# Fusion layer: order of tangent and high part in the last image, and the store of the shared rows as one transfer

## The diff under test

In the last image, the loop on ScalarE issues the tangent of chunk c + 1 ahead of the high part of chunk c; before, the high part of c came first. The 68 shared rows of a quad are stored by one transfer of 68 rows to a strided target (4 images x 17 rows), where four transfers of 17 rows were issued; the counts of the semaphore that follows them change with it. This second edit is in every quad, sixteen in all; the first is in the last image alone.

```diff
@@ SyncE
-            sp.sem_inc(stored_rem, 16 * QUAD)
+            sp.sem_inc(stored_rem, 16)
...
             def store_rem(quad):
                 after(finished_rem, quad + 1)
-                for i in range(QUAD):
-                    sp.dma_start(out_rows[bass.ds((QUAD * quad + i) * tokens + MAIN, REM), :],
-                                 res_rem[REM * i:REM * (i + 1), :]).then_inc(stored_rem, 16)
+                sp.dma_start(out[bass.ds(QUAD * quad, QUAD), MAIN:tokens, :], res_rem).then_inc(stored_rem, 16)
...
-            sp.wait_ge(stored_rem, 16 * QUAD * (quads + 1))
+            sp.wait_ge(stored_rem, 16 * (quads + 1))
@@ ScalarE, after the last slot
-            for c in range(HC):
-                tanh(images - 1, c, FF_WIDE, LAST[2 * c % len(LAST)])
-                hidden_hi(images - 1, 1, c, FF_WIDE)
+            for c in range(HC + 1):
+                if c < HC:
+                    tanh(images - 1, c, FF_WIDE, LAST[2 * c % len(LAST)])
+                if c > 0:
+                    hidden_hi(images - 1, 1, c - 1, FF_WIDE)
@@ VectorE, finish_rem
-                dve.wait_ge(stored_rem, 16 * QUAD * (quad + 1))
+                dve.wait_ge(stored_rem, 16 * (quad + 1))
```

## The computation

```python
h = tok(x, W_embed, b_embed, pos_embed)          # (64, 196, 256)
h = concatenate([h, txt], axis=1)                # (64, 273, 256)
h = h + attn(layernorm(h), Wq, Wk, Wv)           # y / norm(y), y = attended + x
z = layernorm(h)
gate, up = z @ wg.T, z @ wu.T                    # hidden 768, weights int / 127
h = h + (silu(gate) * up) @ wd.T
```

## Where the time went without the edit

| what | before |
|---|---|
| profiled execution | 1577.55 us |
| its span | 1575.6 us |
| TensorE busy | 1535.7 us (97%) |
| VectorE busy | 1139.0 us (72%) |
| ScalarE busy | 958.3 us (61%) |
| GpSimd busy | 799.3 us (51%) |
| first matmul of the last image's products starts | 1554.65 us |
| SyncE's wait for the last stores | 3.7 us |
| longest matmul groups, mean per matmul of 256 columns | 283 to 310 ns |

### One profiled run, no edit

One profiled execution on the slowest core, in us unless ns is written; L12 is line 12 of the kernel. 1 busy time (PEld: TensorE's weight loads), 2 busy tenths in 40 slices (PEclk: granted clock), 3 DMA queues, 4 the chain that ended last, 5 costly groups with the idle time before them and its releaser, 6 DMA issues.

```text
span 1575.6 us, 40362 instructions
## 1 busy us (share of the span) xinstructions
PE 1535.7 (97%) x12075; PEld 1506.2 (96%) x12075; DVE 1139.0 (72%) x3048; ACT 958.3 (61%) x2751; POOL 799.3 (51%) x1574
## 2 busy tenths in 40 slices
PE   7799999999999999999999999999999999999987
PEld 7799999999999999999999999999999999999986
DVE  4677777777767777777777767777777777767774
ACT  5566665666656666665666656666665666656553
POOL 2256455455455456454455455456454465455453
PEclk9999999999999999999999999999999999999999
DMA  6112102121111211102121111211102121111100
GB/s 178 44 51 51 43 22 59 50 59 45 43 33 41 62 50 49 40 24 59 50 59 46 41 36 41 62 50 49 39 25 60 50 59 46 38 39 43 30 19 16
DMA packets 44274, 74.78 MB, mean 47 GB/s; under 512 B 7091, under 2 KB 41207, under 8 KB 41631
## 3 DMA queue, kind: packets, MB, share of 16 engines
q1 hardware_dynamic: 44234, 74.28, 18.0%
HBM read 47.85 MB, written 17.89 MB: 42 GB/s over the span
## 4 chain that ended last, share of the span: by engine, by line
PE 85%; DVE 5%; ACT 5%; issue 3%; POOL 0%; DMA 0%; DVEq 0%; SPq 0%; ACTq 0%; POOLq 0%
PE attention L646 13%; PE attention L647 13%; PE attention L648 12%; PE feed_forward L824 11%; PE feed_forward L825 10%; PE transposing L651 8%; PE feed_forward L856 6%; PE feed_forward L859 6%; PE transposing L707 3%; ACT z_norm L1165 2%; ACT patches_T_hi L1118 1%; PE attention L802 1%; DVE y L1468 1%; DVE x_T L1422 1%; DVE feed_forward_parts L1550 1%
## 5 line engine op out<-in xcount | busy, mean ns | idle before, releaser
L560 POOL TENSOR_TENSOR hid_T_lo<-feed_forward_parts,hid_T_hi 128x256 fp32r<-128x256 f32 (+1 forms) x384 | 295.8, 778 | 96.2 <-ACT hid_T_hi L1118 91.4
L1550 DVE TENSOR_TENSOR feed_forward_parts<-feed_forward_parts,feed_forward 128x256 f32<-128x256 f32 (+1 forms) x378 | 162.5, 430 | 91.6 <-PE feed_forward L825 79.8
L824 PE MATMUL feed_forward<-z_T_hi,w_up_T_hi 128*128 128x256 f32 (+1 forms) x756 | 220.6, 310 | 0.0
L824 PE MATMUL feed_forward<-z_T_hi,w_gate_T_hi 128*128 128x256 f32 (+1 forms) x756 | 213.9, 301 | 0.0
L1541 DVE SCALAR_TENSOR_TENSOR feed_forward_parts<-feed_forward_parts,feed_forward 128x256 f32<-128x256 f32 (+1 forms) x378 | 163.6, 433 | 66.7 <-ACT feed_forward_parts L1204 63.0
L856 PE MATMUL feed_forward<-w_down_T_hi,hid_T_hi 128*128 128x256 f32 (+1 forms) x846 | 208.7, 287 | 1.7 <-POOL hid_T_lo L560 1.7
L859 PE MATMUL feed_forward<-w_down_T_hi,hid_T_lo 128*128 128x256 f32 (+1 forms) x846 | 205.6, 283 | 0.0
L500 POOL TENSOR_TENSOR minus_mean<-mean_var,minus_one 128x2 f32<-128x2 f32 (+1 forms) x128 | 24.9, 194 | 356.0 <-DVE mean_var L1503 324.3
L825 PE MATMUL feed_forward<-z_T_lo,w_up_T_hi 128*128 128x256 f32 (+1 forms) x756 | 203.7, 288 | 0.0
L825 PE MATMUL feed_forward<-z_T_lo,w_gate_T_hi 128*128 128x256 f32 (+1 forms) x756 | 203.6, 288 | 0.0
L1118 ACT ACTIVATE hid_T_hi<-feed_forward_parts 128x256 fp32r<-128x256 f32 (+1 forms) x384 | 164.5, 428 | 64.3 <-DVE feed_forward_parts L1550 64.3
(11 more groups left out here) (201 smaller groups left out, 4854.5 us busy)
## 6 DMA issues: line engine op xcount, KB each, us to landing
raw_pixels<-in_x SPq DMA_DIRECT2D x31, 1176.0 KB
out_h<-result SPq DMA_DIRECT2D x64, 256.0 KB, 2.1
x_rem_stacked<-x_split_rem_hi SPq DMA_DIRECT2D x128, 32.0 KB, 1.9
h<-in_txt SPq DMA_DIRECT2D x64, 60.0 KB, 1.8
x_rem_stacked<-x_split_rem_lo SPq DMA_DIRECT2D x64, 32.0 KB, 1.9
raw_pixels<-in_x SPq DMA_DIRECT2D x2, 588.0 KB
h_rem_next<-in_txt SPq DMA_DIRECT2D x64, 17.0 KB
result<-x_norm_rem_next SPq DMA_DIRECT2D x16, 68.0 KB
```

The source lines that it names most:

```text
L560: nc.gpsimd.tensor_tensor(hidT[1][:, c, 0:ff_cols], hid[HID(m_par, c)][:, 0:ff_cols], hidT[0][:, c, 0:ff_cols].bitcast(F32), ALU.subtract) ...
L824: nc.tensor.matmul(dst, weights[0], right[0], start=start, stop=False)
L1550: nc.vector.tensor_tensor(hid[HID(m_par, c)][:, 0:ff_cols], ga[c % 2][:, 0:ff_cols], (bank or fb[(2 * c + 1) % 3])[:, 0:ff_cols], ALU.mult ...
```

## Forecast, written ahead of the run

TensorE is busy 97% of the span, but the last 21 us were taken as bound by a ring of 1.89 us per chunk, then slow stores. 1577.6 - 2.7 (order) - 2.2 (stores) = 1572.7 us, range 1570.9 to 1574.9.

## On the chip

New time over old: 0.9977, so close to no change.

The kernel after took a median of 1576.31 us in 17 runs (1572.83 to 1580.36); the kernel before, run in turn with it, 1579.98 us in 17 runs (1577.6 to 1583.94). The ratio is 0.9977 with a 95% interval of 0.9970 to 0.9984, that is 2.5 to 4.7 us less. The direction was right; the time lies above the range of 1570.9 to 1574.9 us. Two more sets of runs of the kernel before, made beside the experiments, had medians of 1580.16 us (21 runs) and 1580.11 us (15 runs), so the three first runs, with a median of 1577.6 us, had been at the low end of its spread.

What follows compares the result with a forecast made beforehand.

Steps and rivals of the forecast that it cites:

- The ring on ScalarE: Last 21 us: high part, next chunk's tangent, VectorE products, high part again, 1.89 us per chunk; tangent first saves 2.7 us.
- The clock in that stretch: Last image's 48 product matmuls: eight per chunk priced at 0.15 us each, about 1.2 us per chunk.
- The time to start from: Whole kernel: the forecast gains of 2.7 and 2.2 us were subtracted from 1577.6 us.
- The store: Kernel's end: one 68-row transfer for four of 17 rows, 1.5 to 2.5 us less, 2.2 taken.
- The body: Ahead of the last image: order kept, and fifteen earlier stores leave the path untouched, no time gained or lost.
- the rival: Body: fifteen stores each hold back a text load and TensorE 0.3 us, 4.5 in all; 1579.4 us; no separate chance.

## Looking back

### Why the prediction had the direction and the sizes, but not the time

**The main cause of the gain.** The kernel gets faster at its very end by two separate pieces. With TensorE at the full clock, the stretch from the first product of the last image to its first result falls from 14.0 to 11.26 us, since the tangent of a chunk no longer stands behind the high part of the one before; and the stretch from that result to the end falls from 6.93 to 4.67 us, since the 68 shared rows go out as one transfer. The measured gain is 3.7 us (interval 2.5 to 4.7).

**The ring on ScalarE: right.** The prediction read 1.89 us per chunk from the rows, took the high part out of the ring and found TensorE's matmuls to be the next limit, 2.7 us in all. In the trace of the changed kernel, a chunk takes 1.18 us and the tangent waits for matmuls. With extra matmuls that kept the clock up, 14.00 us of the old order stood against 11.26 of the new: 2.7 us.

**The clock in that stretch: the step that failed for the gain.** The sum priced all 48 product matmuls at 0.15 us, as the one trace of before showed them. In the profiled run of the changed kernel TensorE came to them at a granted clock of 0.50 (1.2 of 2.4 GHz), after a stretch in which it was busy 1.70 of 3 us, and the first 17 or 18 started 0.27 us apart: 18 x 0.12 = 2.2 us, which is the difference between its 13.44 us from the first product to the first result and the 11.26 at the full clock. The old order hides most of this, as its ring leaves TensorE slack: with sixteen extra copies on VectorE that kept TensorE idle for 7 us and let it start the products at the half clock, it took 14.97 us, 0.95 more. So the new order has moved the limit from the ring onto TensorE, and with it the exposure to TensorE's clock. The order is worth 2.7 us where both have the full clock, 1.6 where both start at the half clock (14.97 - 13.37, the new order with the same copies), and 0.6 in the two profiled runs, where only the new one did (14.02 - 13.44). With 2.3 us of the store that makes 5.0, 3.9 and 2.8 us, around the measured 3.7. With twenty-nine extra matmuls in TensorE's gaps ahead of the products, which held the clock up in both traces taken, the medians differ by 4.8 us (1578.94 in 11 runs against 1574.14 in 5), close to the forecast of 4.9 us, though so few runs leave room for about 1 us either way (an estimate from their spread of 2.8 and 2.0 us). The Trainium skill, page "TensorE: Matmul & The Clock Gate", Part 1, says of the matmuls at a kernel's start that the same kernel shows a different number of slow ones from run to run; the traces show the like at this kernel's end, with none in the products of the kernel before and 17 to 18 in those of the kernel after, though the instructions that lead up to them are the same.

**The time to start from: the step that failed for the level.** The prediction subtracted from 1577.6 us, the median of three runs, two of them equal and at the low end. The median of before is 1579.98 to 1580.16 us in three larger sets of 15 to 21 runs, 2.4 to 2.6 us higher; that the first three came out low was luck of the draw. The spread goes with the clock granted during the start of the kernel. In the first 150 us it was 0.98 in the profiled run of before and 0.93 in that of after, with the first result of shared rows at 160.7 and 166.1 us; in the other six traces, 0.93 to 0.95 and 162.7 to 165.9 us. From there to the fifteenth result of shared rows all eight took the same time, to 0.6 us. The miss of 3.6 us (1576.31 - 1572.7) is made of these two terms: 2.4 of the level and 1.2 of the gain. The three timed runs of the changed kernel with a mean granted clock of 0.995, that of the profiled run of before, took 1572.83 to 1574.12 us.

**The store: right.** Four transfers of 17 rows at 22 to 27 GB/s one behind the other were forecast to become one that is 1.5 to 2.5 us shorter, 2.2 taken. The stretch from the first result to the end took 6.93 us in the kernel before, 4.67 with both edits, and 4.64 with the store edit alone: 2.3 us. The new one moves at 59 GB/s on average (68 KB in ten slices of 0.12 us) and rises to 105, four times the rate of a small one. It takes 0.72 us to issue against 1.37 for the four, 0.65 less where 1.0 had been put down; the total was within the range all the same. The Trainium skill, page "DMA: Bandwidth & Descriptors", section "Why a DMA increments its semaphore by 16 and not by 1", says that a transfer is split over the largest number of engines up to 16 that divides the slowest dimension on both sides. By that rule the 17 rows run on one engine, and 68 rows to a target of 4 images x 17 on four. The traces agree: 0.07 of the 16 DMA engines were busy while the four small ones moved (one engine is 0.06), 0.20 while the one of 68 rows did (four are 0.25), and its highest rate is four times 26 GB/s.

**The body: right.** It was expected that the fifteen earlier stores leave the path as it is, against the rival that each holds back a load, 4.5 us in all. With the store edit alone, from the first to the last result of shared rows it took 1409.1 us, where the kernel before took 1408.6.

**What stays open.** How often an unfilled run of either order comes to its last products at the half clock. Of four such traces the two of the old order had the full clock and the two of the new order the half clock; the instructions ahead of the products are the same in all, so this looks like chance, but four traces cannot tell. In all four the clock fell ahead of the products; in the two of the old order it fell earlier and was back at 1.00 some 1.6 us or more before the first product. The timed runs of the single edits (0.8 us less with the order alone, 1.0 with the store alone, with intervals of about 2.8 us) are too coarse to apportion the 3.7 us; their shares rest on the traces. What sets the clock in the first 150 us was not tried, nor whether the lower clock there is the cause of the later start of the body or comes with it.

### What to carry to other kernels

When a change takes an engine's slack away, price the new limit at the worst state that this engine can be in there: a chain that becomes bound by TensorE behind a thin stretch should be summed once at 0.147 and once at 0.27 us per matmul. Take the level from many runs, and compare traces by stretches between two marks, never by their spans, when the start alone moves by 5 us. The four small transfers in a row were worth merging where they stand at the end, 2.3 us; in the body merging them changed nothing that the traces show.

### What the runs showed of the hardware

- The granted clock of TensorE in the same code differs from run to run: 1.00 or 0.50 at the start of the last products, and 0.98 to 0.93 over the first 150 us, together with this kernel's first result of shared rows at 160.7 to 166.1 us.
- Twenty-nine matmuls that compute nothing, put in gaps of TensorE that ended in waits, held the granted clock at 1.00 from the first of them through the last products in both traces taken, and cost nothing that the times show: the old order with them took 1578.94 us against 1580.11, ratio 0.9992 (0.9983 to 1.0001). With the changed kernel they gave 1574.14 us.
- Four stores of 17 KB each, issued one after the other, moved at 22 to 27 GB/s in all, with 0.07 of the 16 DMA engines busy; one of 68 KB to a target of 4 x 17 rows averaged 59 GB/s and reached 105, with 0.20 of them busy.
- Made to start the products at the half clock, the order bound by TensorE took 2.1 us longer (13.37 against 11.26) and the order bound by the ring 0.95 us (14.97 against 14.02).
